# First two token tiles of the output projection issued in the attention block, ahead of the projection's own block

## What was changed

TensorE's program in `attend` gets the projection of tiles 0 and 1 behind its last instruction, the second denominator sum of the last batch. It writes to the two banks of `pm`, whose last maxima have been read by then, and waits for the batches that the two tiles read (3 and 5 of the 16). VectorE adds the two results behind its last normalisation. `project` begins at tile 2 in layers 0, 1 and 3, and at tile 0 in layer 2.

```diff
+ENDING = 2
...
+    made, added = K.count("pr_made"), K.count("pr_added")
...
                     values(B - 1, 1, B // 2 - 1, PAIRS - LAG + i)
                 total(B - 1, 1, 1)
 
+                pe.wait_ge(maxread.sem, maxread.at(B * MP))
+                for t in range(ENDING):
+                    pe.wait_ge(freed.sem, freed.at(((t + 1) * 128 + S - 1) // S))
+                    for a in range(NA):
+                        last = nc.tensor.matmul(pm[:, t, 0:D], K.cT[:, a, t * 128:(t + 1) * 128], K.Bt[:, a, :], start=a == 0, stop=a == NA - 1)
+                    last.then_inc(made.sem, 1)
+
...
                 for n in range(len(PARTS)):
                     invert(B - 1, 1, n)
                 normalize(B - 1, 1)
+                for t in range(ENDING):
+                    dve.wait_ge(made.sem, made.at(t + 1))
+                    nc.vector.tensor_tensor(K.x[:, t, :], K.x[:, t, :], pm[:, t, 0:D], ALU.add).then_inc(added.sem, 1)
...
-def project(K, ahead=None):
+def project(K, begun, ahead=None):
...
-                for t in range(NT):
-                    if t >= 4:
-                        pe.wait_ge(added.sem, added.at(t - 3))
+                for t in range(begun, NT):
+                    if t - begun >= 4:
+                        pe.wait_ge(added.sem, added.at(t - begun - 3))
...
-                for t in range(NT):
-                    dve.wait_ge(made.sem, made.at(t + 1))
+                for t in range(begun, NT):
+                    dve.wait_ge(made.sem, made.at(t - begun + 1))
...
-                    project(K, {0: lambda sp: load_fold_weights(K, ins, 1, K.fold_weights, sp), ...
+                    project(K, 0 if layer == 2 else ENDING, {0: lambda sp: load_fold_weights(K, ins, 1, K.fold_weights, sp), ...
```

More of the change, by code:

```diff
@@ L1102, in attend @@
             c.base += n
-    for c, n in ((const, 8), (cleared, 1), (qround, B), (qhigh, B), (qlow, B), (scored, B * KC), (exped, B * KC), (valued, B * KC), (paired, B * PAIRS),
+    for c, n in ((made, ENDING), (added, ENDING), (const, 8), (cleared, 1), (qround, B), (qhigh, B), (qlow, B), (scored, B * KC), (exped, B * KC), (valued, B * KC), (paired, B * PAIRS),
                  (summed, B * (PAIRS - SUMS)), (dened, B * SUMS), (kept, B), (freed, B), (maxed, B * MP), (maxread, B * MP), (maxcomb, B), (rowed, B),
@@ L1137, in _ @@
             def _(dve):
-                for t in range(NT):
-                    dve.wait_ge(made.sem, made.at(t + 1))
+                for t in range(begun, NT):
+                    dve.wait_ge(made.sem, made.at(t - begun + 1))
                     nc.vector.tensor_tensor(K.x[:, t, :], K.x[:, t, :], bank[:, t % 4, 0:D], ALU.add).then_inc(added.sem, 1)
-    made.base += NT
-    added.base += NT
+    made.base += NT - begun
+    added.base += NT - begun
 def attend_causal(K, ins, qT):
@@ L2377, in attention @@
                         K.fold_weights = fold_weights(K, 2 * layer + 1, K.fold)
-                    project(K, {0: lambda sp: load_fold_weights(K, ins, 1, K.fold_weights, sp), 1: lambda sp: load_fold_weights(K, ins, 3, K.fold_weights, sp),
+                    project(K, 0 if layer == 2 else ENDING, {0: lambda sp: load_fold_weights(K, ins, 1, K.fold_weights, sp), 1: lambda sp: load_fold_weights(K, ins, 3, K.fold_weights, sp),
                                 2: lambda sp: load_fp8_weights(K, sp), 3: lambda sp: load_ternary_weights(K, ins, sp)}.get(layer))
```

## What the kernel has to compute

```python
# layers 0, 1 and 3; H = 16 heads, context L = 1500, latent width 64
scores = jnp.einsum('bhsr,bhlr->bhsl', q_r, k_r)
attn = jax.nn.softmax(scores, axis=-1)
ctx_c = jnp.einsum('bhsl,bld->bhsd', attn, kv_rope)
ctx_lat = jnp.einsum('bhsd,hkd->bshk', ctx_c, w_kc_kv)
out = ctx_lat.reshape(b, s, H * K) @ Wo.T
...
x = x + _L0_xattn_ref(_layernorm(x, axis=-1), ctx_512, ...)
x = x + _L0_ffn_ref(_layernorm(x, axis=-1), ...)
```

## The kernel as it stood

| | before |
|---|---|
| median of 3 executions | 2639.74 us (2638.76 to 2646.78) |
| the profiled execution's own time | 2634.41 us |
| its span | 2632.6 us |
| TensorE busy | 2376.1 us (90%) |
| VectorE busy | 1792.6 us (68%) |
| GpSimd busy | 1471.6 us (56%) |
| ScalarE busy | 951.7 us (36%) |

### Profiler output for the unedited kernel

How to read it: one execution, slowest core, us unless ns; L and a number is a source line. 1 busy time by engine, 2 the same in 40 slices (tenths; PEclk the granted TensorE clock), 3 DMA queues, 4 the chain that set the end, 5 groups by cost and what they waited for, 6 DMA issues and landing times. The chain is left out here.

```text
span 2632.6 us, 41852 instructions
## 1 busy us (share of the span) xinstructions
PE 2376.1 (90%) x14288; PEld 1634.0 (62%) x14288; DVE 1792.6 (68%) x2972; ACT 951.7 (36%) x1301; POOL 1471.6 (56%) x854
## 2 busy tenths in 40 slices
PE   5979999998899997999999889987878799999955
PEld 5645555556799886555555679976544555555542
DVE  6856777762499896677777229974576577777557
ACT  2213444442233332454444223322221344444412
POOL 2747888893155551688889305531100188898900
PEclk9988999999799998899999969987889899999977
DMA  7553453524344333244443334410100444435110
GB/s 247 200 149 93 98 117 87 123 71 143 83 120 126 116 112 86 63 113 105 99 117 76 117 95 113 118 30 17 48 1 0 94 103 103 114 90 120 33 48 15
DMA packets 113498, 250.36 MB, mean 95 GB/s; under 512 B 45798, under 2 KB 69334, under 8 KB 112176
## 3 DMA queue, kind: packets, MB, share of 16 engines
q1 hardware_dynamic: 113392, 248.96, 35.9%
HBM read 226.13 MB, written 22.78 MB: 95 GB/s over the span
## 5 line engine op out<-in xcount | busy, mean ns | idle before, releaser
L1043 DVE TENSOR_REDUCE at_mx<-at_pm 112x1 f32<-112x500 f32 x1152 | 722.2, 668 | 298.0 <-PE at_pm L855 297.5
L830 POOL TENSOR_TENSOR at_pp<-at_p 125x896 f32<-125x896 f32 x288 | 631.6, 2194 | 180.7 <-ACT at_p L1019 180.5
L1019 ACT ACTIVATE at_p<-at_sc 125x896 f32<-125x896 f32 x576 | 497.9, 915 | 606.1 <-PE at_sc L889 606.0
L900 PE MATMUL at_cx<-at_p,keys_v 125*64 125x448 f32 x2304 | 495.7, 551 | 0.0
L837 POOL TENSOR_TENSOR at_pp<-at_pp 125x896 f32<-125x896 f32 x192 | 405.9, 2114 | 11.5
L855 PE MATMUL at_pm<-keys_kr,at_qr 64*112 64x500 f32 x1152 | 293.5, 455 | 26.7 <-DVE at_mx L1043 18.4
L855 PEld LDWEIGHTS at_pm<-keys_kr,at_qr 64*112 64x112 f32 x1152 | 142.1, 175 | 225.1 <-DVE at_mx L1043 164.2
L1825 POOL TENSOR_TENSOR ex_al<-ex_a,ex_ah 128x896 fp32r<-128x896 f32 x64 | 137.6, 2150 | 241.4 <-ACT ex_ah L1798 241.4
L900 PEld LDWEIGHTS at_cx<-at_p,keys_v 125*64 125x64 f32 x2304 | 140.2, 136 | 209.0 <-issue 170.8
L880 PE MATMUL at_sc<-at_qh,keys_kh 64*125 64x448 f32 x1152 | 221.4, 370 | 0.0
L889 PE MATMUL at_sc<-at_shift,at_pick 64*125 64x448 f32 x1152 | 219.4, 367 | 0.0
(11 more groups left out here) (310 smaller groups left out, 3803.7 us busy)
## 6 DMA issues: line engine op xcount, KB each, us to landing
keys_kr<-keys_turned_high SPq DMA_DIRECT2D x96, 375.0 KB, 8.8
keys_kh<-keys_turned_high SPq DMA_DIRECT2D x96, 375.0 KB, 5.1
keys_kl<-keys_turned_low SPq DMA_DIRECT2D x96, 375.0 KB, 7.3
keys_v<-keys_roped SPq DMA_DIRECT2D x48, 375.0 KB
ex_cx<-choice SPq DMA_DIRECT2D x32, 336.0 KB, 4.8
ex_cx<-choice SPq DMA_DIRECT2D x32, 224.0 KB, 4.3
ex_cx<-choice SPq DMA_DIRECT2D x16, 448.0 KB, 4.5
w_f<-in_Wg SPq DMA_DIRECT2D x32, 192.0 KB, 2.7
```

The source lines that it names most:

```text
L830: nc.gpsimd.tensor_tensor(pp[:, slot, :, :], p[:, 2 * i % SLOTS, :, :], p[:, (2 * i + 1) % SLOTS, :, :], ALU.add).then_inc(paired.sem, 1)
L900: last = nc.tensor.matmul(cx[64 * z:64 * z + 64, 0, 0:W], v[:, u, c, :], p[:, c % SLOTS, z, :], start=c == 0, stop=c == KC - 1)
L1019: nc.scalar.activation(p[:, c % SLOTS, :, :], sc[0:KP, c % 2, :, 0:W], ACT.Exp).then_inc(exped.sem, 1)
L1043: nc.vector.tensor_reduce(mx3[:, u, at:at + 1], pm[0:PW, m % 2, 0:MW], AX.X, ALU.max).then_inc(maxread.sem, 1)
```

## On the chip

Run time went down by 0.95%.

| | before | after |
|---|---|---|
| median of the executions | 2639.25 us (2636.9 to 2646.78, 4) | 2618.95 us (2609.57 to 2620.06, 4) |
| the profiled execution's own time | 2634.41 us | 2609.57 us |
| its span | 2632.6 us | 2607.8 us |

The ratio is 0.9905, interval [0.9884, 0.9925]: about 25 us less, from 2639.74 us to 2614.7 us (2609.1 to 2619.9). The medians alone differ by 20.3 us. The profiled execution of the changed kernel, 2609.57 us, was the fastest of its four; the other three took 2617.88, 2620.01 and 2620.06 us.

What follows compares the result with a forecast made beforehand. The prediction took the attention ends as serial and the projection as bound by TensorE. Savings of 6.8 + 6.8 + 6.4 = 20 us from 2639.7 us gave 2619.7 us, predicted as 2620 us, range 2615 to 2630.

Steps and rivals of the forecast that it cites:

- everything is serial there: End of attention: TensorE idles 4.99 us while ScalarE copies and VectorE inverts and normalises, then starts the projection.
- nothing holds the moved tiles: In TensorE's pause after the last denominators: batches 3 and 5 are long done, so two tiles take 6.9 us from 616.50.
- tile 2 starts 2.9 us later than the projection did: Start of the projection block in layer 0: tile 2 starts at about 624.4, 2.9 us later than the projection did.
- the slow start of about 2.8 us: First projection tile, slowed by a granted clock of 0.50: a pause of about 1 us keeps the clock, saving about 2.8 us.
- The sum over the three places: Attention ends of layers 0, 1 and 3: savings of 6.8 + 6.8 + 6.4 = 20 us.
- the router or the experts could wait for later weight loads: After the projection: loads start 2.9 us later; each layer could give back all and 1 us more, ending at about 2643 us.
- the clock could fall in spite of a shorter pause: At the projection's start: the clock falls despite the shorter pause; some 4 us per layer stay, giving 2628 us.
- all that follows waits for the last add: After each projection: later work waits for its last add, so the 20 us gain should reach the kernel's end.

## Afterwards

### Why the forecast of 20 us held at its place and the range was still too narrow

The main cause of the measured gain (25 us by the ratio, 20.3 us by the medians): at the end of three attention blocks TensorE stood idle for 5 us while ScalarE and VectorE normalised the last batch. The change puts two tiles of the projection there. From the start of the last denominators to the last add into the stream the place shrank from 33.20, 33.12 and 32.79 us in layers 0, 1 and 3 to 26.41, 26.40 and 26.41 us, 19.9 us together (19.0 us against a second profile of the kernel before, whose places measured 32.69, 32.71 and 32.80 us). Two things make this up:

- TensorE's clock, 7.9 us (7.0 us against the second profile). With matmuls of one tile issued in the pause for nothing, and all seven tiles still in their block, the places measured 30.41 us in each layer and the kernel took 0.9967 [0.995, 0.9984] of its time. In the kernel before, TensorE ran at a granted clock of 1.00 up to the pause and began the projection at 0.50, its level of 1.2 GHz; with the pause cut to 1.34 us it stayed at 1.00 (2.4 GHz). The Trainium skill, "TensorE: Matmul & The Clock Gate", in its part 1 on the clock gate, says that the throttled state is the default and that activity releases it; the trace agrees, with 0.50 after 4.99 us of idleness and 1.00 after 0.79 us.
- The moved work itself, the other 12.0 us, or 4.0 us per layer: two tiles of 3.45 us leave the block, and the block starts 2.89 us later, because the second tile ends after VectorE is done.

Point by point:

- That everything is serial there, TensorE idles for 4.99 us, and nothing holds the moved tiles: right. They began 0.91 us after the last denominators' matmuls had begun. (Their batches were done long before. Of the seven tiles only the last, tokens 768 to 895, reaches into the last two batches, which begin at token 784; the tile before it ends at 767.)
- That tile 2 starts 2.9 us later than the projection did: measured 2.89 us.
- That the slow start of about 2.8 us goes, for the clock is kept over a pause of about 1 us: measured 6.51 to 3.73 us, over a pause of 0.79 us. The loads that start with the block did not slow the first tile: with the pause filled it took 3.73 us beside a DMA share of 0.97.
- The sum over the three places, 6.8 + 6.8 + 6.4 = 20 us: measured 6.79 + 6.72 + 6.38 = 19.9 us. That it agrees to 0.1 us is in part luck, for the slow start itself differs between two profiles of the kernel before, 6.51 and 6.01 us in layer 0, and against the second the sum is 19.0 us.
- That the router or the experts could wait for later weight loads, and give back all: did not happen. The router of layer 0 took 33.15 us after against 32.87 us before, and from its result to the next layer's last denominators it took 791.84 us against 794.24 us.
- That the clock could fall in spite of a shorter pause: no. Even 1.67 us, with one tile moved, left it at 1.00.
- That all that follows waits for the last add, so that the gain reaches the end and the kernel takes 2620 us, 2615 us at the least: this is the step that failed. The change of all other stages was put at nothing without a measurement, with 5 us of room below. Between the first two profiles it was -5.0 us (all outside the three places, up to the last store: 2524.07 against 2529.04 us), and in a second profile of the same changed code it was +3.0 us (2532.02 us). By the ratio the kernel stands at 0.9905 x 2639.74 = 2614.7 us, 0.3 us below the range, interval 2609.1 to 2619.9 us. Its own median was 2618.95 us, and three of its four executions, 2617.88 to 2620.06 us, lie inside the range; only the fourth, 2609.57 us, lies below it. A range that allowed for what the other stages do by themselves would have gone down to about 2610 us.

Is the excess of 5 us part of the change? The runs speak against it, without excluding a small share. In time, one tile moved gave 16.6 us (13.2 to 19.8), the filled pause 8.7 us (4.2 to 13.2), and two tiles, run again beside them, 22.2 us (18.7 to 25.6). At the places they gave 17.3, 7.9 and 19.9 us against the first profile of the kernel before, and 0.9 us less each against the second. So the places explain each within its interval. Two tiles lie at the low end of theirs, so a systematic gain of 2 or 3 us outside the places stays possible; no stage shows it. One stage, from the store of layer 1's routing result to the load of layer 2's quantised weights, was about 3 us longer in both profiles with two tiles moved (329.67 and 329.00 against 326.54 us) and the next 3 us shorter (616.61 and 616.62 against 619.66 us). But the profile with the pause filled and no tile moved shows the same, 332.87 and 616.54 us.

### What to carry to other kernels

Look for the pause of TensorE at the end of a block where another engine finishes the last batch, and put work there whose inputs have long been ready; count the first instructions behind the pause too, for their slow clock can be a large part of the gain (2.8 us of 6.8 us here). Work that just fits the pause gets most of it: one tile gave 5.9 us of the 6.8 us. When a change is worth under 1%, check its value at the place, and profile both kernels twice: here the changed kernel's place repeated within 0.02 us, the one before, with a slow start in it, only within about 0.5 us. Give the total a range as wide as two profiles of the same code differ, 7.9 us in span here.

### What was not expected of the hardware

Identical code lost or gained 3 us in the same stage by TensorE's clock alone: the router of layer 0 took 32.87 or 35.88 us in the kernel before, and 33.15 or 35.77 us in the changed one, at mean granted clocks of 0.69 and 0.62. A gain made earlier can be hidden that way in a single profile; whether an earlier start makes a stage slower is not shown, as the kernel before has both lengths too. In the profiled execution with the pause filled, the places were 7.9 us shorter and the rest 8.3 us longer (the router of layer 0 35.79 us, that of layer 1 48.46 us), so that its span was 2633.1 us against 2632.6 us before, while the timed executions had a median 10.5 us lower than the kernel before. The Trainium skill, "TensorE: Matmul & The Clock Gate", says in its part 1 on the clock gate that the number of matmuls at the slow level at a kernel's start varies from run to run of the same kernel. These pairs of profiles show such a spread in the middle of a kernel, 3 us in a stage of 33 us.
